# Moving one subtraction on VectorE ahead of the next image's statistics, and two row scatters on GpSimd behind the roots

## What was changed

In GpSimd's `norms`, the scatters ahead of the first roots are those of `t` 0 and 1 (four) and no longer of 0 to 2 (six); the other twelve come behind them, where ten did. In VectorE's `tokens`, at `j == 1`, `exps_low` comes ahead of `head_norm` and no longer behind it. Nothing else is changed: the same instructions run on the same engines.

```diff
@@ norms @@
                     settle(nc.gpsimd)
                     if not spread:
-                        scatter(range(0, 3))
+                        scatter(range(0, 2))
                 if runs(b + 1):
                     pool.wait_ge(ln1_var_ready, b + 2)
                     at_least(pool, normed, b + 1)
                     nc.gpsimd.tensor_tensor(ln1_rstd, ln1_var, half_pow[:, 0:BLOCKS], ALU.pow).then_inc(ln1_pow, 1)
                 if runs(b - 3) and not spread:
-                    scatter(range(3, BLOCKS))
+                    scatter(range(2, BLOCKS))
@@ tokens @@
                     if j == 1 and runs(q):
                         add_context()
+                    if j == 1 and runs(b):
+                        exps_low(j)
                     if j == 1 and runs(h):
                         head_norm()
-                    if j == 1 and runs(b):
-                        exps_low(j)
```

## The program it belongs to

```python
def _L1_attn_ref(inputs):
    scores = jnp.einsum('bnd,bmd->bnm', inputs, inputs) / jnp.sqrt(d_k)
    weights = jax.nn.softmax(scores, axis=-1)
    context = jnp.einsum('bnm,bmd->bnd', weights, inputs)
    return context
...
    x = _L0_conv_ref(x, ...)
    t = _to_tokens(x)
    t = t + _L1_attn_ref(_ln_t(t))
    t = t + _L1_ffn_ref(_ln_t(t), Wr, br, ln_g, ln_b, W1, b1, W2, b2)
```

## Where the time went without the edit

| | |
|---|---|
| measured, median of 3 | 1481.15 us (1477.82 to 1482.22) |
| profiled execution | 1482.26 us, span 1480.2 us |
| PE busy | 1378.5 us (93%) |
| DVE busy | 1065.6 us (72%) |
| ACT busy | 924.9 us (62%) |
| POOL busy | 980.7 us (66%) |
| chain that ended last | PE 73%, DVE 15%, ACT 4% |

### Profiler output for the unedited kernel

How to read it: one execution, slowest core, us unless ns; L and a number is a source line. 1 busy time by engine, 2 the same in 40 slices (tenths; PEclk the granted TensorE clock), 3 DMA queues, 4 the chain that set the end, 5 groups by cost and what they waited for, 6 DMA issues and landing times.

```text
span 1480.2 us, 35816 instructions
## 1 busy us (share of the span) xinstructions
PE 1378.5 (93%) x11400; PEld 1232.2 (83%) x11400; DVE 1065.6 (72%) x3438; ACT 924.9 (62%) x1823; POOL 980.7 (66%) x889
## 2 busy tenths in 40 slices
PE   5998999998896999999999998898999999999996
PEld 5897999997563777777777776788899999999995
DVE  6786777776575578788878838676566778776774
ACT  3565888785674666666666636454445677766664
POOL 4786888885442126777777746777777766576674
PEclk9998999999997999999999979999999999999998
DMA  7540000001862002111211100222332465544333
GB/s 282 214 185 29 0 0 0 0 0 70 315 199 74 1 2 72 61 43 64 88 39 43 39 24 32 69 81 81 94 116 81 135 203 164 174 127 154 123 112 110
DMA packets 77460, 136.82 MB, mean 92 GB/s; under 512 B 13781, under 2 KB 54237, under 8 KB 77185
## 3 DMA queue, kind: packets, MB, share of 16 engines
q1 hardware_dynamic: 57680, 91.94, 19.0%
q0 software_dynamic: 16896, 34.64, 6.8%
q10 hardware_dynamic: 2736, 8.39, 1.4%
HBM read 72.91 MB, written 63.05 MB: 92 GB/s over the span
## 4 chain that ended last, share of the span: by engine, by line
PE 73%; DVE 15%; ACT 4%; issue 3%; DMA 2%; POOL 2%; DVEq 0%; ACTq 0%; SPq 0%; POOLq 0%
PE ps L1914 15%; PE ps L1896 13%; PE ps L1674 8%; PE ps L1781 7%; PE ps L1759 6%; PE ps L1683 4%; PE ps L1731 4%; PE ps L1690 4%; PE ps L1653 3%; PE ps L1661 2%; DVE maps L1316 2%; PE ps L1905 2%; PE ps L1723 2%; DVE maps L1303 2%; DVE maps L1337 1%
## 5 line engine op out<-in xcount | busy, mean ns | idle before, releaser
L863 POOL DMA_INDIRECT expert_out<-maps x272 | 312.8, 1150 | 138.9 <-issue 90.9
L829 POOL DMA_INDIRECT routed<-maps x256 | 263.5, 1029 | 137.5 <-issue 77.1
L1914 PE MATMUL ps<-x_sb,maps 128*128 x2176 | 265.7, 275 | 3.5 <-ACT maps L1040 2.5
L1914 PEld LDWEIGHTS ps<-x_sb,maps 128*128 128x128 f32 x2176 | 253.8, 192 | 4.3 <-issue 4.3
L1896 PE MATMUL ps<-in_parts,w_parts 128*128 128x256 f32 x1632 | 231.4, 292 | 9.9 <-DVE in_parts L1588 9.4
L1896 PEld LDWEIGHTS ps<-in_parts,w_parts 128*128 128x128 f32 x1632 | 206.3, 193 | 11.8 <-DVE in_parts L1588 11.0
L1040 ACT ACTIVATE maps<-ps,maps 128x256 f32<-128x256 f32 x544 | 213.9, 483 | 0.0
L1759 PE MATMUL ps<-maps 128*128 128x512 f16 x768 | 190.1, 385 | 1.7 <-DVE maps L1311 1.4
L1032 ACT CAST in_parts<-ps 128x256 fp32r<-128x256 f32 x136 | 50.6, 372 | 191.4 <-PE ps L1905 191.3
L978 ACT ACTIVATE maps<-ps,small 128x1024 f32<-128x1024 f32 x96 | 106.6, 1111 | 86.6 <-PE ps L1759 86.6
L1674 PE MATMUL ps<-x_sb 128*128 128x128 f32 x1024 | 137.8, 279 | 3.9 <-DVE x_sb L1192 3.9
(11 more groups left out here) (232 smaller groups left out, 2832.6 us busy)
## 6 DMA issues: line engine op xcount, KB each, us to landing
x_sb<-routed SPq DMA_DIRECT2D x136, 136.0 KB, 2.2
maps<-expert_out SPq DMA_DIRECT2D x15, 1024.0 KB, 6.1
maps<-gate_conv SPq DMA_DIRECT2D x27, 512.0 KB, 3.5
x_sb<-in_x SPq DMA_DIRECT2D x6, 2048.0 KB, 10.2
gate_conv<-maps SPq DMA_DIRECT2D x16, 512.0 KB, 2.8
gate_conv<-x_sb SPq DMA_DIRECT2D x16, 512.0 KB, 2.6
out<-x_sb ACTq DMA_DIRECT2D x15, 512.0 KB, 5.7
expert_out<-maps POOLq DMA_INDIRECT x272
```

Of the source, the lines that this page charges most:

```text
L829: nc.gpsimd.indirect_dma_start(out=routed, out_offset=bass.IndirectOffsetOnAxis(ap=place_u[:, 1 - s, i:i + 1], axis=0), in_=route_rows[:, ...
L863: nc.gpsimd.indirect_dma_start(out=expert_out, out_offset=bass.IndirectOffsetOnAxis(ap=y_to[:, to, a:a + 1], axis=0), in_=y_rows[:, slot, ...
L1914: ins = nc.tensor.matmul(ps[:, 1, (s * SUB + a) * P:(s * SUB + a + 1) * P], hid[:, s, m, a * P:(a + 1) * P], w2[:, ds(e, 1), m * P:(m + 1) ...
```

## Timing with the edit

About level: a run takes 0.38% more time than it did.

The changed kernel takes 1487.69 us, the median of six runs (1484.42 to 1489.14), against 1479.75 us (1477.74 to 1482.22) for the kernel before on the same occasions. The ratio is 1.0038, with a 95% interval from 1.0024 to 1.0052: slower, by 7.9 us between the medians. The quotient of the two medians would be 1.0054; by the ratio the difference is 5.6 us, so the size of the loss is known only to be some 5 to 8 us. The profiled execution has a span of 1485.6 us, 5.4 us over that of before.

A forecast was written before the change was run, and what follows sets the result against it. TensorE bounded the kernel before; after the change a GpSimd-VectorE loop would set about 11 laps, 6.6 us longer, less 3 for slack and first images: about 4 us slower, 1485 us, range 1474 to 1493.

The forecast's parts named there:

- TensorE's wait for the low part goes: TensorE's wait for the low part of the second exponentials, about 0.75 us in each of 11 images, vanishes: 8 us gained.
- Two scatters more between the roots cost 2.5 us, with 1.24 us of slack: On GpSimd, two moved scatters precede the second roots, which end 1.7 us later in the lap, against 1.24 us of slack.
- The loop's sum of 28.8 us: GpSimd-VectorE loop: 17.7 plus 2.5 for scatters, 7.2 plus 1.2 for the subtraction, 0.2 for signals; lap before 28.1 us.
- The first images gain 1 us: In the first images the change gains 1 us, taken off the loss of the laps with scatters.
- Some 0.6 us a lap for 11 laps, less 2 us of slack: 4.6 us: About 11 laps with scatters, set by the loop, each take some 0.6 us longer, 6.6 us, less 2 us of slack absorbed.

## Looking back

### Why the prediction was right, and where its terms were off

The forecast was slower, 1485 us in a range of 1474 to 1493. Measured were 1487.69 us against 1479.75 for the kernel before: 7.9 us between the medians, and 5.6 by the ratio of 1.0038. Direction and range held.

A lap, in what follows, is the time from one start of GpSimd's second roots (those of the second layer norm) to the next, one for each image; the first roots are those of the next image's first layer norm. The main cause is the one forecast: the two scatters moved behind the first roots lengthen a loop between GpSimd and VectorE until it, and not TensorE, sets the lap. The loop runs from GpSimd's first roots through the scatters and the second roots to VectorE's undo, the rows of the tail (the rows of the second layer norm), the context added, the statistics of the next image, and back. From the first roots to the second it grew from 14.73 to 17.27 us, and the whole loop came to 28.73 us a lap, where the lap before was 28.14.

With the subtraction moved and the two scatters put back, the kernel took 1471.9 us against 1482.7 for the kernel before, and a lap took 27.48 us, all of which TensorE was busy. With only the scatters moved it took 1490.5. With the subtraction moved and two scatters more behind the first roots, fourteen in all, it took 1521.3, and an undisturbed lap 31.26 us. So the scatters cost the time. The subtraction alone brings 10.8 us, but once the scatters are moved little of it is left, some 3 us that are not clear of the noise (1490.5 against 1487.7, from two occasions, with ratios whose intervals overlap): it saves time of TensorE, which then no longer sets the lap.

**TensorE's wait for the low part goes** (the low part of the exponentials, which VectorE makes by the subtraction that was moved). Right. It was 8.2 us in 11 images and is gone. The forecast put the worth of it at 8 us if nothing else intervened; the subtraction moved alone brought 10.8 us.

**Two scatters more between the roots cost 2.5 us, with 1.24 us of slack.** Right. The stretch grew by 2.54 us, and VectorE came to wait for the second roots in 10 images, 18.5 us in all, where it had not waited before.

**The loop's sum of 28.8 us.** Right in this kernel: two laps in a row took 28.73 us. The terms added up because the moved subtraction ran while GpSimd was waiting, so that the first roots kept their 1.67 us.

**The first images gain 1 us.** Mis-sized. In the two images in which nothing is scattered yet the second roots came 4.2 us sooner. Two of TensorE's waits for the low part, 2.8 us, lay there, and the step had left them out; what makes up the rest was not followed up.

**Some 0.6 us a lap for 11 laps, less 2 us of slack: 4.6 us.** Mis-sized. Nothing was absorbed: the lap that leads to the third image, the first with scatters, lost 2.6 us at once, and the ten after it 7.5 us, 10.1 in all. The mean of the ten laps went from 28.4 to 29.1 us, so 0.75 us each; one long lap of 31.66 us, in which scattered rows landed only after 6.37 us, is a part of that. The forecast had taken one undisturbed lap for all. The two errors lie on opposite sides and partly cancel: 10.1 lost less 4.2 gained, less 0.8 that came back behind the ten laps, is 5.1, and with the stages behind it 5.4 us of span, where the forecast had about 4. That the total came so close is in part luck.

**What the forecast did not see.** It closed the loop through the second roots alone. With these taken two scatters sooner the kernel grew slower still, to 1501.7 us: the rows of the tail also wait until the scatters have landed, 2.28 us or more after the sending of the last begins, and VectorE waited 35.1 us for that in 10 images. And it took the subtraction for a full 1.2 us of the loop, which led me to expect no loss from the scatters moved alone. Left behind the statistics, the subtraction runs beside the first roots and stretches them from 1.67 to 2.57 us, and the lap became 29.17 us. The two scatters are enough for the loss; the order of the subtraction changes it little once they are moved.

### What to carry to other kernels

Where several engines each run a fixed order over pipelined images, look for the closed chains between them and add each one up: what an engine does between two of its waits is free only as long as the sum stays under the time of an image. Work on a side engine that fills a wait costs nothing; the same work moved behind that wait first uses up the slack of the loop and is then paid in full, at 2.5 us an image for two scatters here (28.73 to 31.26 us a lap). Before two parts of a change go in together, run each alone: here one brought 10.8 us and the other cost 7.9. Do not add the two up either: the sum would be a gain of 2.9 us, and together they lost 5 to 8, as the scatters make GpSimd and VectorE set the lap, and then time saved on TensorE counts for little.

### What the runs showed of the hardware

GpSimd's roots stretch when VectorE makes a subtraction of 1024 numbers a partition beside them. With an overlap of 1.04 us they took 2.57 us and not 1.67. The run with only VectorE's order changed shows it too: in the early images, where nothing is scattered, the first roots took 2.54 us three times in the kernel before, each starting 0.17 or 0.18 us behind the subtraction, and 1.64 us three times with the subtraction moved ahead of the statistics and done before they began. In the kernel before, one that overlapped for 0.38 us (680.99 against the subtraction's end at 681.37) took 1.91 us, and a scatter that started within the subtraction took 1.85 us and not 0.96; these two were read from the trace and not tried. The Trainium skill, in "SBUF — State Buffer", section "Who interferes with whom", says that a VectorE instruction with two inputs in SBUF contends with a GpSimd instruction that reads SBUF. By that rule this subtraction, which has both inputs there, should hold up the roots, and the trace agrees, with 0.90 us of delay.

A scatter's landing is a cost apart from its issue. Each takes 1.26 us on GpSimd (0.96 and 0.30 to the next), and it has landed 2.28 us after its sending began, where nothing disturbs it. Some land late: in the changed kernel two landings on the chain of waits took 5.33 and 6.37 us, with fourteen scatters behind the first roots one took 7.66 us. Why was not tried.
